# Averaging duplicate edges in the softmax scale instead of removing them from the window index

## The edit

The pass over `rel_g` (L1095) goes away, so every copy of a repeated edge stays in its window. In its place a new step `denominators` multiplies the sum of exponentials by the number of copies that were found, at least one: with n copies each one then carries 1/n of the summed weight. The step has its own semaphore `u_den`, and stands between `exp_sums` and `inverses` in the body of the second loop; the planes of `r4` behind it move up by one.

```diff
--- before.py
+++ after.py
@@ -264,8 +264,8 @@
         g_gather = [sem(f"g_gather{j}") for j in range(RB)]
         f_T, f_XT, f_OT, f_h1, f_H1, f_h2, f_H2, f_OE, f_seg, f_acc, f_same = (
             sem(f"f_{n}") for n in ("T", "XT", "OT", "h1", "H1", "h2", "H2", "OE", "seg", "acc", "same"))
-        u_OT, u_U, u_log, u_max, u_L, u_EX, u_EQ, u_EW, u_found, u_sum, u_rec, u_scale, u_head, u_OH = (
-            sem(f"u_{n}") for n in ("OT", "U", "log", "max", "L", "EX", "EQ", "EW", "found", "sum", "rec",
+        u_OT, u_U, u_log, u_max, u_L, u_EX, u_EQ, u_EW, u_found, u_sum, u_den, u_rec, u_scale, u_head, u_OH = (
+            sem(f"u_{n}") for n in ("OT", "U", "log", "max", "L", "EX", "EQ", "EW", "found", "sum", "den", "rec",
                                     "scale", "head", "OH"))
         u_D = sem("u_D")
         u_Q, u_agg, u_R, u_y, u_acc = (sem(f"u_{n}") for n in ("Q", "agg", "R", "y", "acc"))
@@ -1092,8 +1092,6 @@
             on_deg(dve.tensor_reduce(proof[:, 2:3], deg[:, 0, :], AX_X, ALU.max))
             on_deg(dve.tensor_scalar(proof[:, 1:2], proof[:, 2:3], float(LL), None, ALU.is_gt))
             on_deg(dve.tensor_reduce(proof[:, 3:4], pairs[:], AX_X, ALU.add))
-            on_deg(dve.scalar_tensor_tensor(out=rel_g[:], in0=pairs[:], scalar=-64.0, in1=rel_g[:], op0=ALU.mult,
-                                            op1=ALU.add))
             dve.wait_ge(deg_pe, 1)
             k, from_ = 1, 0
             on_deg(dve.tensor_copy(deg_up[:, 0, :], deg[:, 0, :]))
@@ -1211,17 +1209,22 @@
                 done(dve, u_EX, t, j)
                 dve.tensor_reduce(r4[:, 1], EX[:, j], AX_X, ALU.add).then_inc(u_sum, 1)
 
+            def denominators(t, j):
+                done(dve, u_sum, t, j)
+                dve.scalar_tensor_tensor(out=r4[:, 2], in0=edge_cols(found, t, j)[:, :, 0], scalar=1.0, in1=r4[:, 1],
+                                         op0=ALU.max, op1=ALU.mult).then_inc(u_den, 1)
+
             def inverses(t, j):
-                done(dve, u_sum, t, j)
-                dve.reciprocal(r4[:, 2], r4[:, 1]).then_inc(u_rec, 1)
+                done(dve, u_den, t, j)
+                dve.reciprocal(r4[:, 3], r4[:, 2]).then_inc(u_rec, 1)
 
             def edge_scales(t, j):
                 done(dve, u_rec, t, j)
-                dve.tensor_tensor(r4[:, 3], r4[:, 2], edge_cols(found, t, j)[:, :, 1], ALU.mult).then_inc(u_scale, 1)
+                dve.tensor_tensor(r4[:, 4], r4[:, 3], edge_cols(found, t, j)[:, :, 1], ALU.mult).then_inc(u_scale, 1)
 
             def head_weights(t, j):
                 done(dve, u_scale, t, j)
-                dve.tensor_tensor(EX[:, j], EX[:, j], r4[:, 3].unsqueeze(2).to_broadcast([P, TG, M]),
+                dve.tensor_tensor(EX[:, j], EX[:, j], r4[:, 4].unsqueeze(2).to_broadcast([P, TG, M]),
                                   ALU.mult).then_inc(u_head, 1)
 
             def window_places(t, j):
@@ -1260,6 +1263,7 @@
 
                 back(window_places, t, j, 2)
                 back(exp_sums, t, j, 2)
+                back(denominators, t, j, 2)
                 back(inverses, t, j, 2)
                 back(edge_scales, t, j, 2)
                 back(head_weights, t, j, 2)
```

## The program it belongs to

```python
def _L1_gnn_ref(data, edge_src, edge_dst, edge_vals, var_u, var_c, var_w, var_b):
    x_u = data @ var_u
    x_v = data @ -var_u
    logits = x_u[edge_src] + x_v[edge_dst] + var_c
    q = jax.nn.softmax(logits, axis=-1)          # 8 heads
    x_sep = data[edge_dst] * edge_vals[:, None]
    y = jnp.zeros((num_v, var_w.shape[-1]), dtype=data.dtype)
    for m in range(var_c.shape[0]):
        agg = jax.ops.segment_sum(q[:, m:m + 1] * x_sep, edge_src, num_segments=num_v)
        y = y + agg @ var_w[m]
    return y + var_b
...
h = jnp.maximum(_layernorm(x, axis=-1), 0.0)
x = x + _L1_gnn_ref(h, src, dst, edge_weight, L1_gnn_var_u, L1_gnn_var_c, L1_gnn_var_w, L1_gnn_var_b)
```

## The kernel as it stood

| | us |
|---|---|
| median of 3 runs | 2245.96 |
| lowest and highest | 2243.44, 2253.78 |
| the profiled execution's own time | 2253.78 |
| its span, first to last instruction | 2251.9 |

### Its profile

The page is one execution under the profiler, slowest core; times in us unless marked ns, Lnnn a source line. Parts: engine busy times, 40 slices in busy tenths (PEclk is TensorE's granted clock), DMA queues, the critical chain, the costliest instruction groups (busy, mean ns, idle before and its releaser), DMA issues.

```text
span 2251.9 us, 53928 instructions
## 1 busy us (share of the span) xinstructions
PE 1692.7 (75%) x9941; PEld 1182.1 (52%) x9941; DVE 1296.3 (58%) x5609; ACT 853.7 (38%) x2528; POOL 1614.0 (72%) x1700
## 2 busy tenths in 40 slices
PE   4788899988999899999984666666666666666665
PEld 3455555555555555555453555555455555555554
DVE  6344434434344344444325777777777777777775
ACT  1333333333333333333213444444444444444442
POOL 2777777777777777777446777777777777777773
PEclk8799989999899998898755555555555555555555
DMA  2544444444444444444214443444443444433442
GB/s 72 122 102 99 97 97 98 95 97 99 92 103 95 100 96 97 96 100 96 53 58 108 100 102 101 101 100 102 100 101 101 101 101 101 101 101 101 101 101 63
DMA packets 353333, 216.98 MB, mean 96 GB/s; under 512 B 284831, under 2 KB 325882, under 8 KB 353057
## 3 DMA queue, kind: packets, MB, share of 16 engines
q0 software_dynamic: 66800, 113.26, 22.5%
q1 hardware_dynamic: 284822, 102.20, 18.8%
q10 hardware_dynamic: 1684, 1.24, 0.2%
HBM read 209.80 MB, written 6.69 MB: 96 GB/s over the span
## 4 chain that ended last, share of the span: by engine, by line
issue 25%; POOL 23%; PE 19%; DMA 15%; DVE 10%; DVEq 4%; ACT 2%; POOLq 0%; ACTq 0%; SPq 0%
POOL X L602 14%; POOL G L610 9%; DMA G<-table_node_and_list,slot_s 9%; DMA X<-table_src,slot_s 5%; PE bank L1404 4%; PE bank L1387 4%; PE bank L1413 3%; PE bank L1395 2%; DVE EQW L1189 2%; DVEq L1243 2%; PE bank L1423 1%; DVE L L1207 1%; ACT EX L831 1%; PE bank L1405 1%; DVE L L1198 1%
## 5 line engine op out<-in xcount | busy, mean ns | idle before, releaser
L602 POOL DMA_INDIRECT X<-table_src,slot_s x825 | 790.9, 959 | 292.4 <-issue 269.9
L610 POOL DMA_INDIRECT G<-table_node_and_list,slot_s x825 | 783.5, 950 | 285.5 <-issue 181.8
L1515 PE MATMUL bank<-Q,G 125*64 125x128 f32 x1650 | 419.9, 427 | 346.7 <-DVE Q L1237 346.7
L1515 PEld LDWEIGHTS bank<-Q,G 125*64 125x64 f32 x1650 | 316.8, 223 | 365.0 <-DVE Q L1237 233.2
L1387 PE MATMUL bank<-filler 128*128 128x384 bf16 x1100 | 380.1, 346 | 2.2 <-issue 2.2
L1045 DVE TENSOR_TENSOR sT<-sT,bank 65x16 f32 x275 | 46.2, 168 | 558.1 <-PE bank L1423 523.0
L831 ACT ACTIVATE EX<-L 125x24 f32<-125x24 f32 x275 | 61.2, 223 | 554.6 <-DVE L L1207 552.6
L1404 PE MATMUL bank<-XT,w_ex 128*64 128x375 f32 x550 | 257.7, 553 | 5.1 <-issue 5.1
L763 ACT COPY XT<-bank 128x375 f32<-128x375 f32 x275 | 129.9, 472 | 332.4 <-PE bank L1395 316.2
L1413 PEld LDWEIGHTS bank<-w,H 65*125 65x125 f32 x1650 | 235.5, 202 | 0.0
L1413 PE MATMUL bank<-w,H 65*125 65x64 f32 x1650 | 224.8, 275 | 0.0
(11 more groups left out here) (168 smaller groups left out, 2231.3 us busy)
## 6 DMA issues: line engine op xcount, KB each, us to landing
KBT<-in_dst SPq DMA_DIRECT2D x550, 70.3 KB, 2.3
X<-in_edge_attr SPq DMA_DIRECT2D x275, 93.8 KB
HK<-keys SPq DMA_DIRECT2D x275, 93.8 KB
X<-table_src,slot_s POOLq DMA_INDIRECT x825
G<-table_node_and_list,slot_s POOLq DMA_INDIRECT x825
BW<-table_dst_parts SPq DMA_DIRECT2D x275, 6.0 KB
UW<-table_logit_src_parts SPq DMA_DIRECT2D x275, 0.8 KB, 1.5
table_node_and_list<-sm SPq DMA_DIRECT2D x1, 1562.5 KB
```

Source lines behind the costliest of these rows:

```text
L602: pool.indirect_dma_start(X[:, j, q, D:2 * D], None, tA, bass.IndirectOffsetOnAxis(ap=slot_s[:, j, q:q + 1], axis=0)).then_inc(gat_a[0][j] ...
L610: pool.indirect_dma_start(G[:, j, q, :], None, tH, bass.IndirectOffsetOnAxis(ap=slot_s[:, j, q:q + 1], axis=0)).then_inc(g_gather[j], 16)
L1515: last = pe.matmul(bank[2 + j % 2][0:D, 0:WM], G[0:P, j, q, 0:D], Q[:, j % 2, q].rearrange("p m n -> p (m n)"), start=(q == 0), stop=(q == ...
```

## Timing with the edit

Slower: a run takes 2.3% more time than it did.

The changed kernel takes 2298.86 us (median of 4 runs, 2293.59 to 2308.1) against 2245.62 (4 runs). The ratio is 1.0232, with a 95% interval of 1.0206 to 1.026: 53.2 us or 2.3% slower. 2313.8 was forecast, with a range of 2282 to 2330. The profiled execution took 2296.56 us, with a span of 2294.8.

The account below looks back on a forecast made before the run. VectorE's chain (floor 3.71 us per group) and GpSimd's gathers (3.76) were both taken as full; 82.1 us added less 14.3 of vanishing waits gave +67.8 on the 2245.96 median: 2313.8 us, range 2282 to 2330.

Parts of the forecast that it names:

- rival D: Idle before L1183 is real slack, 0.392 us per group, so the layer would not change: 2246 us; chance 0.06.
- sum of 67.8 us: Added VectorE time in the second loop, 82.1 us, less 14.3 us of waits that disappear.
- Term 3: Address of the added operation on VectorE: a register instruction behind the wait, 0.107 us more in 264 of 275 groups.
- So I take two: The added operation and L1220, reading neighbouring columns of found, each have a register instruction; if shared, 0.196 us throughout.
- rival A: Added operation and L1220 share one address register: +39.6 us, 2286 us; chance 0.18.
- Terms 1 and 2: Added operation on VectorE: its own duration, 0.161 us, and handing on through a semaphore, 0.035 us, per group.
- The wait that could absorb: VectorE's true wait for the gather before L1183, 0.052 us per group, 14.3 us in all, taken off the cost.
- B: A further register instruction for the added step, for semaphore count or address: +28 us over the sum, 2342 us; chance 0.07.
- C: The added operation's wait costs nothing, 0.116 us per group: +17.6 us, 2264 us; chance 0.04.

## Looking back

### Why the prediction was right, and where its sum was off

The mechanism held, and the sum did not. The idle ahead of L1183 was no slack (rival D wanted some 2138 us with one gather; it was 2229). Both engines stood at the same pace before: a link less is worth 1.9 us there and 52.8 after. The removed pass was hidden. The waits disappeared and L1181's spacing became 1082.2/274 = 3.95 us, where 4.01 was forecast. The sum of 67.8 us came out at 51.1 in the loop. It is off by two errors of opposite sign, and that they partly cancel is luck: with the first alone the forecast would have been 25 us too high.

- **Term 3, the address, was mis-sized.** "So I take two" was wrong: one register instruction per group was forecast for the added operation in 264 groups, 28.2 us, and it has one in 33 groups, 3.5 us. That is -24.7. L1051's three uses, on which I went, are three addresses; the added operation reads the very address that `reverse_sums` computed one group earlier in the same loop body, the slice's first column, and only where the loop's branch lies between the two (one group in eight) is it computed anew. That the register is kept from there is inferred from the counts (33, and L1223's 264 unchanged); no run tried it alone. It was rival A in its price and not in its way: A had the added operation share with L1220, which keeps its own.
- **The collisions were missed, and the longer idle at one place of the loop,** together about +12 us: 5.4 come off with two of three gathers, and 6.3 are left in the run with one, some 2 of them collisions of L1227 and some 4 the idle at the seventh place. The cause of that idle is open.
- Terms 1 and 2 held: 0.164 us of duration where nothing collides and 0.034 of handing on, 0.198 against 0.196. The wait that could absorb was 18.6 us instead of 14.3, or -4: the smallest idle seen at a place can still hold some wait, as 0.32 at the seventh place does, where 0.29 is left with one gather.

67.8 - 24.7 + 12 - 4 = 51. Rival A with its 2286 left out the collisions and that idle, and lay 13 us too low; the forecast's 2313.8 lay 15 too high. So the time did not decide between them; the counts of register instructions did. B and D did not occur. C, the free wait, is refuted by the pair of a chained operation (48 us) and an unwaited one (none). The rule of the Trainium skill (VectorE: DVE Perf Modes, "The DRAIN you can't avoid" and "Rules for kernel authors"), that the number of operations counts and not that of semaphores, does not hold in this chain of 125x3 operations: a further one with nothing waiting for it cost nothing, one that is waited for 0.20 us.

### What to carry to other kernels

Where two engines run a loop at the same pace, an instruction removed from one is worth nothing and one added costs nearly all of itself: find the real spare first, by the smallest idle at each place of the unrolled loop, not by the releaser's name. For small operations count the links of the dependence chain, not the operations, and put what depends on nothing into their gaps. Before pricing an address look for the same slice used earlier in the same loop body.

### What the runs showed of the hardware

- L1181 on VectorE, which reads two tensors, lasts up to 73 ns longer (432 and not 359) where it starts between 43 ns before and 26 ns after an indirect gather on GpSimd; in 180 starts further away it never does. In other phases the gather is what gets longer: 1014 ns on average with one more link in the kernel before, against 949.
- A chained 125x3 operation on VectorE costs 0.20 us, an unwaited one in its gap 0 (both from start to start, in the changed kernel and in the run with the unwaited operation).
- A register instruction of 57 ns in the chain costs 0.107 us, one of 40 ns 0.088.
- One place in eight of the unrolled loop can idle 0.12 us longer on VectorE, 0.41 and not 0.29 us; whether and where it does changes with the instructions in the body, and the cause is open.
